# Attention of a five-stage hybrid kernel: row sums applied on GpSimd, and the turned probabilities copied by two engines in turn

## The chip, the cores and the metric

The kernel runs on one core of a Trainium2 chip. The metric is the device time of one execution in microseconds (us); three runs of the kernel before took 451.34, 451.69 and 456.78 us, median 451.69. Engines are named as the profile names them: PE is the matrix engine, PEld its weight loads, DVE is VectorE, ACT is ScalarE, POOL is GpSimd, SP issues the transfers.

## The reference

A (2, 16, 16, 64) tensor goes through six blocks in float32: an edge attention with a small MLP, a rotary self-attention, a second self-attention, a mixture of 8 experts, a six-layer selective scan, and a last expert block. The change touches the second and third block. Both are plain softmax attention over N = 256 tokens, for B = 2 batches and 8 heads, so 16 heads each:

```
scores = q @ k^T                      # 256 x 256 for each head
p      = exp(scores - rowmax)         # row sums are kept beside it
p      = p / rowsum
out    = p @ v                        # then the output projection
```

In the rotary block a head is 8 wide; in the second attention it is 64 wide.

## The kernel before, in words

All engines run their own program, written out by hand, in the order of the code; semaphores alone tie them together, and an engine waits in place. There is no scheduler.

Both attentions use the same loop, `attention(base, ...)`, written once for each engine; `base` is 0 for the rotary block and 16 for the second. A head i has two halves a of 128 query rows. Its scores lie in one of four PSUM banks, its probabilities in one of two SBUF slots (`probs`, slot i % 2), its transposed probabilities in one of four (`probsT`).

For head i, in order of its data:

- PE, line 369 (rotary) or 419 (second): the scores of a pair of heads, 8 products in all.
- DVE, line 785: `tensor_reduce`, the negated row maximum, 128x512 from PSUM.
- ACT, line 1110: `activation` Exp, two of 128x256, each with its row sum read out behind it.
- DVE, line 790: `reciprocal` of the two sums.
- DVE, line 793: two `tensor_scalar` of 128x256 that multiply the probabilities by it, in place.
- PE, line 351: four 128x128 transposes into PSUM bank 6 or 7.
- ACT, line 1117 (the profile shows it under line 1069, the helper `copy`): the copy of the 128x512 transposed ones to `probsT`.
- PE, line 379 (rotary) or 431 (second): the products with v, 8 for a pair of heads.
- DVE, line 819, in the second attention alone: the pair's output taken out of PSUM (`take_values`).

The order on each engine is what matters. PE's loop over pairs p runs: scores of pair p+1, transposes of head 2p, values of pair p-1, transposes of head 2p+1. DVE's loop over heads runs: maximum of head i, then reciprocal and products of head i-1, and after an odd head the take-out. ACT's runs: exponentials of head i, then the copy of head i-1.

On POOL the four query masks `qm` (line 1314, a 128x256 product with a column of `lane_mask` each) are made ahead of the rotary attention; the first score products wait for two of them and for `roped` (DVE, line 770). Behind them on POOL stand eight 128x256 `tensor_scalar` (line 1318) that scale the experts' weights, and small preparations of the first scan layer (lines 1325 to 1336). Between the two attentions DVE and ACT run a layer norm (lines 653 to 671 and 663), and PE the projections.

Of the kernel before, what the change touches and what calls it, by code (L numbers as in the profile page):

```python
# [15 lines left out]
ALU = mybir.AluOpType  # L16
# [3 lines left out]
P = 128  # L20
# [4 lines left out]
H8 = 8  # L25
# [51 lines left out]
def hybrid(nc, x, const, w0, w1, w2, w3, w5, wm, rows, out):  # L77
    ctx = ExitStack()
    with ctx:
# [175 lines left out]
        def _(pe):  # L255
# [78 lines left out]
            def attention(base, score_ops, value_ops):  # L334


                n = B * H8 // 2
                for p in range(-1, n + 1):
                    if p + 1 < n:
                        if p >= 1:  # L340
                            pe.wait_ge(sem("h_exp"), 2 * base + 4 * p)
                        score_ops(p + 1)
                    for t in range(2):
                        i = 2 * p + t
                        if 0 <= p < n:
                            pe.wait_ge(sem("h_norm"), 2 * base + 2 * i + 2)
                            if i >= 2:
                                pe.wait_ge(sem("h_pT"), base + i - 1)
                            for a in range(2):
                                for m in range(2):  # L350
                                    last = pe.transpose(PS[:, 6 + t, m * N + a * P:m * N + (a + 1) * P],  # L351
                                                        probs[:, t, a, m * P:(m + 1) * P], ident)
                            last.then_inc(sem("h_t"), 1)
                        if t == 0 and p >= 1:
                            pe.wait_ge(sem("h_pT"), base + 2 * p)
                            value_ops(p - 1).then_inc(sem("h_av"), 1)

            def r_scores(p):
# [288 lines left out]
        def _(v):  # L647
# [131 lines left out]
            def attention(base, after_pair):  # L779

                n = B * H8
                for i in range(n + 1):
# [4 lines left out]
                    if i >= 1:  # L787
                        j = i - 1
                        v.wait_ge(sem("h_exp"), 2 * base + 2 * j + 2)
                        v.reciprocal(rowinv[:, j], rowsum[:, j]).then_inc(sem("h_inv"), 1)  # L790
                        v.wait_ge(sem("h_inv"), base + j + 1)
                        for a in range(2):
                            v.tensor_scalar(probs[:, j % 2, a], probs[:, j % 2, a], rowinv[:, j, a:a + 1], None,  # L793
                                            ALU.mult).then_inc(sem("h_norm"), 1)
                        if j % 2 and j >= 3:
                            after_pair(j // 2 - 1)
                after_pair(n // 2 - 1)

            attention(0, lambda p: None)
            v.wait_ge(sem("h_av"), B * H8 // 2)  # L800
# [266 lines left out]
        def _(act):  # L1067
# [33 lines left out]
            def attention(base):  # L1101

                n = B * H8
                for i in range(n + 1):
                    if i < n:
# [3 lines left out]
                        for a in range(2):  # L1109
                            act.activation(probs[:, i % 2, a], PS[:, i % 4, a * N:(a + 1) * N], ACT.Exp,  # L1110
                                           bias=rowmax[:, i, a:a + 1], accum_out=rowsum[:, i, a:a + 1])\
                                .then_inc(sem("h_exp"), 1)
                    if i >= 1:
                        act.wait_ge(sem("h_t"), base + i)
                        if i >= 5:
                            act.wait_ge(sem("h_av"), base // 2 + (i - 5) // 2 + 1)
                        copy(probsT[:, (i - 1) % 4].rearrange("p a n -> p (a n)"), PS[:, 6 + (i - 1) % 2])\
                            .then_inc(sem("h_pT"), 1)

            attention(0)  # L1120
# [154 lines left out]
        def _(pool):  # L1275
# [35 lines left out]
            pool.wait_ge(sem("r_rope"), 1)  # L1311
            pool.wait_ge(sem("lanes"), 3)
            for k in range(4):
                pool.tensor_scalar(qm[:, k], roped[:, 0], lane_mask[:, k:k + 1], None, ALU.mult).then_inc(sem("r_qm"), 1)

            pool.wait_ge(sem("ld_w3"), 16)
            for e in range(NE):
                pool.tensor_scalar(w1g[:, e * HID2:(e + 1) * HID2], W3.of(w3t, "w1")[:, e * HID2:(e + 1) * HID2],
# [103 lines left out]

            prep_weights(0, 0, 0)
            prep_rates(0, 0, 0)
            pool.wait_ge(sem("ln_aggr"), 5 * NG)
            pool.tensor_scalar(lnv[:, 8], mv[:, 5, :, 1], 1.0 + EPS, EPS * EPS, ALU.mult, ALU.add).then_inc(sem("u0_rate"), 1)  # L1426
            pool.wait_ge(sem("u0_rate"), 1)
# [112 lines left out]
```

## Time and profile before

The profiled execution took 455.09 us, with a span of 453.3 us; the three runs above have their median 3.4 us lower. Busy shares over the whole span:

| engine | busy us | share |
|---|---|---|
| PE | 347.9 | 77% |
| DVE | 330.4 | 73% |
| ACT | 251.1 | 55% |
| POOL | 214.1 | 47% |

The scan from about 185 us on takes more than half the span. The rotary attention runs from about 57 to 92 us, the second from about 108 to 143 us. A share over the span says little about these two stretches; the timeline (start, duration, engine, line, operation, then in brackets how long the engine had been idle and who ended that) and the windows are the views to read them by. In the chain of waits over the whole span, PE's transposes of line 351 have 4% and DVE's products of line 793 have 2%.

### The profile page before, as it was taken

Reading aid. Unit: us, or ns where it says so; the run is one execution under the profiler, and the core shown is the slowest. Engines: PE = TensorE matmul, PEld = TensorE weight load, DVE = VectorE, ACT = ScalarE, POOL = GpSimd, SP = SyncE. Lnnn points to the kernel's source line nnn. Section 1 sums busy time; section 2 is a strip of 40 time slices with the busy share of each in tenths; the row PEclk is TensorE's granted clock in tenths of the full one; section 3 lists DMA queues with packets and bytes.
Section 4 is the critical chain, followed back from the end, with each engine's and each line's share of the span. In section 5 each row is a group of like instructions: output and inputs, shape, how many; then the busy total and the mean of one; then the engine's idle time right before and its main releaser. Section 6 shows DMA issues by size and latency. Waiting matters only on the chain.

```text
span 453.3 us, 5620 instructions
## 1 busy us (share of the span) xinstructions
PE 347.9 (77%) x1700; PEld 237.5 (52%) x1700; DVE 330.4 (73%) x547; ACT 251.1 (55%) x681; POOL 214.1 (47%) x224
## 2 busy tenths in 40 slices
PE   4884579866997798538898888888889798886483
PEld 2483345444555543315665656656566465664352
DVE  2994577637683613238999899989997999799663
ACT  2311047822783462367687586767867768584061
POOL 1750190000000000158888787887897788776000
PEclk9895568967799599558999899899998998998768
DMA  7700000000000000050524506416144142340000
GB/s 254 330 1 0 1 0 2 1 0 1 1 1 1 0 1 0 0 188 1 188 69 157 187 3 226 135 52 217 38 157 175 50 187 64 125 180 8 1 0 12
DMA packets 10400, 34.16 MB, mean 75 GB/s; under 512 B 2200, under 2 KB 2568, under 8 KB 10248
## 3 DMA queue, kind: packets, MB, share of 16 engines
q1 hardware_dynamic: 10376, 33.88, 20.7%
q8 instruction: 11, 0.18, 0.2%
q14 instruction: 13, 0.11, 0.1%
HBM read 33.49 MB, written 0.38 MB: 75 GB/s over the span
## 4 chain that ended last, share of the span: by engine, by line
PE 49%; DVE 31%; ACT 11%; issue 5%; POOL 1%; DMA 1%; SPq 0%; DVEq 0%; ACTq 0%; POOLq 0%
PE PS L557 15%; DVE big L965 8%; PE PS L351 4%; PE PS L268 3%; ACT PS L1209 3%; PE PS L536 3%; DVE big L953 3%; DVE big L972 3%; PE PS L431 2%; PE PS L520 2%; PE PS L369 2%; PE PS L379 2%; ACT sg L1172 2%; PE PS L479 2%; DVE big L793 2%
## 5 line engine op out<-in xcount | busy, mean ns | idle before, releaser
L965 DVE TENSOR_TENSOR_SCAN big<-PS,big 128x1024 f32<-128x1024 f32 x48 | 109.3, 2285 | 1.7 <-POOL big L1393 1.4
L557 PE MATMUL PS<-big,cst 128*128 128x256 f32 x384 | 95.9, 407 | 0.0
L1209 ACT ACTIVATE PS<-dt,amat 128x255 f32<-128x255 f32 x192 | 79.7, 463 | 25.5 <-DVE dt L937 21.6
L1393 POOL TENSOR_TENSOR big<-dtu,big 128x1024 f32<-128x1024 f32 x36 | 84.3, 2356 | 6.5 <-DVE dtu L940 6.5
L557 PEld LDWEIGHTS PS<-big,cst 128*128 128x128 f32 x384 | 76.8, 205 | 14.9 <-issue 3.7
L1069 ACT ACTIVATE big<-PS 128x512 f32<-128x512 f32 x43 | 25.5, 597 | 36.1 <-PE PS L351 12.8
L972 DVE TENSOR_TENSOR big<-big,PS 128x1024 f32<-128x1024 f32 x36 | 43.8, 1217 | 0.9
L1426 POOL TENSOR_SCALAR lnv<-mv 128x4 f32<-128x4 f32 x1 | 0.4, 419 | 87.5 <-DVE mv L656 87.5
L1110 ACT ACTIVATE big<-PS,big 128x256 f32<-128x256 f32 x64 | 29.5, 471 | 15.0 <-DVE big L785 15.0
L536 PE MATMUL PS<-stack,pick_b 96*128 96x256 bf16 x144 | 23.0, 284 | 17.9 <-DVE big L972 10.2
L351 PE MATMUL PS<-cst,big 128*128 128x128 f32 x128 | 24.2, 319 | 6.7 <-DVE big L793 6.7
L1401 POOL TENSOR_TENSOR big<-big 128x1024 f32<-128x1024 f32 x12 | 28.3, 2360 | 1.1 <-DVE big L965 1.1
L785 DVE TENSOR_REDUCE big<-PS 128x2 f32<-128x512 f32 x32 | 21.7, 684 | 7.5 <-PE PS L369 5.0
L351 PEld LDWEIGHTS PS<-cst,big 128*128 128x128 f32 x128 | 15.5, 157 | 20.2 <-DVE big L793 16.8
L536 PEld LDWEIGHTS PS<-stack,pick_b 96*128 96x128 bf16 x144 | 11.4, 99 | 27.8 <-DVE big L972 13.6
L1075 ACT ACTIVATE lnv<-mv,eps_t 128x4 f32<-128x4 f32 x7 | 2.1, 297 | 40.6 <-DVE mv L656 40.6
L1379 POOL TENSOR_TENSOR big<-big,quad_t 128x256 f32<-128x256 f32 x24 | 14.2, 613 | 15.9 <-ACT big L1195 15.9
L793 DVE TENSOR_SCALAR big<-big 128x256 f32<-128x256 f32 x64 | 20.6, 363 | 1.1
L1195 ACT ACTIVATE big<-PS,quad_t 128x256 f32<-128x256 f32 x48 | 18.8, 474 | 0.4
L1165 ACT ACTIVATE ht<-PS,wmt 64x256 f32<-64x256 f32 x24 | 11.2, 469 | 11.6 <-PE PS L502 11.3
L548 PE MATMUL PS<-cst 128*128 128x256 f32 x66 | 17.4, 402 | 0.0
L516 PE MATMUL PS<-uc,wmt 128*112 128x256 f32 x24 | 8.7, 447 | 9.9 <-DVE uc L910 9.9
(273 smaller groups left out, 681.2 us busy)
## 6 DMA issues: line engine op xcount, KB each, us to landing
big<-spill SPq DMA_DIRECT2D x48, 512.0 KB, 5.5
wmt<-in_wm SPq DMA_DIRECT2D x6, 418.0 KB, 3.2
w3t<-in_w SPq DMA_DIRECT2D x1, 1588.0 KB, 13.1
w2t<-in_w SPq DMA_DIRECT2D x1, 896.0 KB, 9.9
cst<-in_const SPq DMA_DIRECT2D x1, 848.0 KB, 7.7
w5t<-in_w SPq DMA_DIRECT2D x1, 812.0 KB, 14.6
w0t<-in_w SPq DMA_DIRECT2D x1, 416.5 KB, 3.7
w1t<-in_w SPq DMA_DIRECT2D x1, 385.0 KB, 8.2
```

The source lines that it names most:

```text
L351: last = pe.transpose(PS[:, 6 + t, m * N + a * P:m * N + (a + 1) * P], probs[:, t, a, m * P:(m + 1) * P], ident)
L536: last = pe.matmul(PS[:, 4 + c, s * N:(s + 1) * N], pick_b[0:96, col:col + 1].to_broadcast([96, P]), stack[b][0:96], start=True, stop=True)
L557: last = pe.matmul(yps, ident, hc[:, g, s], start=False, stop=(g == NSG - 1 and s == SG - 1))
L785: v.tensor_reduce(rowmax[:, i], PS[:, i % 4].rearrange("p (a m) -> p a m", a=2), AX.X, ALU.max, negate=True).then_inc(sem("h_max"), 1)
L793: v.tensor_scalar(probs[:, j % 2, a], probs[:, j % 2, a], rowinv[:, j, a:a + 1], None, ALU.mult).then_inc(sem("h_norm"), 1)
L965: v.tensor_tensor_scan(flat(hst[g][:]), flat(da[g % 2]), flat(dbu[:, g]), 0.0, ALU.mult, ALU.add).then_inc(sem("m_h"), 1)
L972: v.tensor_tensor(hc[:, g], hst[g][:], BCv, ALU.mult).then_inc(sem("m_hc"), 1)
L1069: copy = lambda dst, src, **kw: act.activation(dst, src, ACT.Copy, **kw)
L1110: act.activation(probs[:, i % 2, a], PS[:, i % 4, a * N:(a + 1) * N], ACT.Exp, bias=rowmax[:, i, a:a + 1], accum_out=rowsum[:, i, a:a + 1])\
L1209: one = act.activation(da[g % 2][:, n, 1:N], dt[b][:, 1:N], ACT.Exp, scale=amat[k][:, col:col + 1])
L1393: pool.tensor_tensor(dbu[:, g], dtu[b][:].unsqueeze(1).to_broadcast([P, SG, N]), bsp[b][:, SG * (g - 1):SG * g], ALU.mult).then_inc(sem("m ...
L1401: pool.tensor_tensor(hc[:, 1], hst[1][:], csp[b][:], ALU.mult).then_inc(sem("m_hc_pool"), 1)
```

## The change

Four things change, all in the attention loops and on POOL:

1. The two `tensor_scalar` of a head on DVE are gone. POOL makes one `tensor_tensor` over both halves, 128x512, with the reciprocal broadcast, in place (a new function `attention` in POOL's program).
2. The copy of the transposed probabilities is ACT's for even heads (semaphore h_pT) and DVE's for odd heads (h_pTo, a new function `odd_turned`). DVE makes it behind the reciprocal of the next even head.
3. The take-out of a pair's values on DVE comes one pair later than before.
4. The four query masks are `tensor_tensor` with a broadcast column in place of `tensor_scalar`.

```diff
--- before.py
+++ after.py
@@ -343,16 +343,17 @@
                     for t in range(2):
                         i = 2 * p + t
                         if 0 <= p < n:
-                            pe.wait_ge(sem("h_norm"), 2 * base + 2 * i + 2)
-                            if i >= 2:
-                                pe.wait_ge(sem("h_pT"), base + i - 1)
+                            pe.wait_ge(sem("h_norm"), base + i + 1)
+                            if p >= 1:
+                                pe.wait_ge(sem("h_pTo" if t else "h_pT"), base // 2 + p)
                             for a in range(2):
                                 for m in range(2):
                                     last = pe.transpose(PS[:, 6 + t, m * N + a * P:m * N + (a + 1) * P],
                                                         probs[:, t, a, m * P:(m + 1) * P], ident)
                             last.then_inc(sem("h_t"), 1)
                         if t == 0 and p >= 1:
-                            pe.wait_ge(sem("h_pT"), base + 2 * p)
+                            pe.wait_ge(sem("h_pT"), base // 2 + p)
+                            pe.wait_ge(sem("h_pTo"), base // 2 + p)
                             value_ops(p - 1).then_inc(sem("h_av"), 1)
 
             def r_scores(p):
@@ -788,13 +789,20 @@
                         j = i - 1
                         v.wait_ge(sem("h_exp"), 2 * base + 2 * j + 2)
                         v.reciprocal(rowinv[:, j], rowsum[:, j]).then_inc(sem("h_inv"), 1)
-                        v.wait_ge(sem("h_inv"), base + j + 1)
-                        for a in range(2):
-                            v.tensor_scalar(probs[:, j % 2, a], probs[:, j % 2, a], rowinv[:, j, a:a + 1], None,
-                                            ALU.mult).then_inc(sem("h_norm"), 1)
-                        if j % 2 and j >= 3:
-                            after_pair(j // 2 - 1)
+                        if j % 2 == 0 and j >= 2:
+                            odd_turned(base, j - 1)
+                            if j >= 4:
+                                after_pair(j // 2 - 2)
+                odd_turned(base, n - 1)
+                after_pair(n // 2 - 2)
                 after_pair(n // 2 - 1)
+
+            def odd_turned(base, j):
+
+                v.wait_ge(sem("h_t"), base + j + 1)
+                if j >= 4:
+                    v.wait_ge(sem("h_av"), base // 2 + (j - 4) // 2 + 1)
+                v.tensor_copy(probsT[:, j % 4].rearrange("p a n -> p (a n)"), PS[:, 7]).then_inc(sem("h_pTo"), 1)
 
             attention(0, lambda p: None)
             v.wait_ge(sem("h_av"), B * H8 // 2)
@@ -1110,11 +1118,11 @@
                             act.activation(probs[:, i % 2, a], PS[:, i % 4, a * N:(a + 1) * N], ACT.Exp,
                                            bias=rowmax[:, i, a:a + 1], accum_out=rowsum[:, i, a:a + 1])\
                                 .then_inc(sem("h_exp"), 1)
-                    if i >= 1:
+                    if i % 2:
                         act.wait_ge(sem("h_t"), base + i)
                         if i >= 5:
                             act.wait_ge(sem("h_av"), base // 2 + (i - 5) // 2 + 1)
-                        copy(probsT[:, (i - 1) % 4].rearrange("p a n -> p (a n)"), PS[:, 6 + (i - 1) % 2])\
+                        copy(probsT[:, (i - 1) % 4].rearrange("p a n -> p (a n)"), PS[:, 6])\
                             .then_inc(sem("h_pT"), 1)
 
             attention(0)
@@ -1311,8 +1319,16 @@
             pool.wait_ge(sem("r_rope"), 1)
             pool.wait_ge(sem("lanes"), 3)
             for k in range(4):
-                pool.tensor_scalar(qm[:, k], roped[:, 0], lane_mask[:, k:k + 1], None, ALU.mult).then_inc(sem("r_qm"), 1)
-
+                pool.tensor_tensor(qm[:, k], roped[:, 0], lane_mask[:, k:k + 1].to_broadcast([P, N]), ALU.mult).then_inc(sem("r_qm"), 1)
+
+            def attention(base):
+
+                for j in range(B * H8):
+                    pool.wait_ge(sem("h_inv"), base + j + 1)
+                    pool.tensor_tensor(probs[:, j % 2], probs[:, j % 2], rowinv[:, j].unsqueeze(2).to_broadcast([P, 2, N]),
+                                       ALU.mult).then_inc(sem("h_norm"), 1)
+
+            attention(0)
             pool.wait_ge(sem("ld_w3"), 16)
             for e in range(NE):
                 pool.tensor_scalar(w1g[:, e * HID2:(e + 1) * HID2], W3.of(w3t, "w1")[:, e * HID2:(e + 1) * HID2],
@@ -1422,6 +1438,7 @@
 
             prep_weights(0, 0, 0)
             prep_rates(0, 0, 0)
+            attention(B * H8)
             pool.wait_ge(sem("ln_aggr"), 5 * NG)
             pool.tensor_scalar(lnv[:, 8], mv[:, 5, :, 1], 1.0 + EPS, EPS * EPS, ALU.mult, ALU.add).then_inc(sem("u0_rate"), 1)
             pool.wait_ge(sem("u0_rate"), 1)
```

PE's program, rotary attention, from the scores of the third pair on (line 351 the transposes, 369 and 370 the scores, 379 and 380 the values; the brackets name the semaphores waited for). Before:

```order
L369 MATMUL PS<-big 128x256 [waits r_qm,h_exp]
L369 MATMUL PS<-big 128x256 x3
L351 MATMUL PS<-cst,big 128x128 [waits h_pT,h_norm]
L351 MATMUL PS<-cst,big 128x128 x3
L379 MATMUL PS<-big 32x256 [waits h_pT]
L379 MATMUL PS<-big 32x256 x3
L351 MATMUL PS<-cst,big 128x128 [waits h_pT,h_norm]
L351 MATMUL PS<-cst,big 128x128 x3
L369 MATMUL PS<-big 128x256 [waits r_qm,h_exp]
```

And now:

```order
L370 MATMUL PS<-big 128x256 [waits r_qm,h_exp]
L370 MATMUL PS<-big 128x256 x3
L351 MATMUL PS<-cst,big 128x128 [waits h_pT,h_norm]
L351 MATMUL PS<-cst,big 128x128 x3
L380 MATMUL PS<-big 32x256 [waits h_pTo,h_pT]
L380 MATMUL PS<-big 32x256 x3
L351 MATMUL PS<-cst,big 128x128 [waits h_pTo,h_norm]
L351 MATMUL PS<-cst,big 128x128 x3
L370 MATMUL PS<-big 128x256 [waits r_qm,h_exp]
```

No instruction of PE moves; only the semaphores change: the values wait for two copies, each of another engine, and the transposes of an odd head wait for h_pTo.

DVE's program in the same stretch (785 and 786 the maximum, 790 and 791 the reciprocal, 793 the products, 805 the new copy). Before:

```order
L785 TENSOR_REDUCE big<-PS 128x2 [waits h_score]
L790 RECIPROCAL big<-big 128x2 [waits h_exp]
L793 TENSOR_SCALAR big<-big 128x256 [waits h_inv]
L793 TENSOR_SCALAR big<-big 128x256
L785 TENSOR_REDUCE big<-PS 128x2 [waits h_score]
L790 RECIPROCAL big<-big 128x2 [waits h_exp]
L793 TENSOR_SCALAR big<-big 128x256 [waits h_inv]
L793 TENSOR_SCALAR big<-big 128x256
```

And now:

```order
L786 TENSOR_REDUCE big<-PS 128x2 [waits h_score]
L791 RECIPROCAL big<-big 128x2 [waits h_exp]
L786 TENSOR_REDUCE big<-PS 128x2 [waits h_score]
L791 RECIPROCAL big<-big 128x2 [waits h_exp]
L805 COPY big<-PS 128x512 [waits h_t]
L786 TENSOR_REDUCE big<-PS 128x2 [waits h_score]
```

The products are gone, and in every second round a copy stands ahead of the next maximum.

POOL's program from the query masks on. Before (1314 the masks, 1318 the experts' weights):

```order
L1314 TENSOR_SCALAR big<-big,lane_mask 128x256 [waits lanes,r_rope]
L1314 TENSOR_SCALAR big<-big,lane_mask 128x256 x3
L1318 TENSOR_SCALAR big<-w3t 128x256 [waits ld_w3]
L1318 TENSOR_SCALAR big<-w3t 128x256 x7
L1325 TENSOR_TENSOR hbias<-wmt,half_t 128x1 [waits ld_wm0]
L1326 TENSOR_TENSOR wcv<-wmt 128x256
L1334 TENSOR_TENSOR amat<-zero_t,alog 128x16 [waits m_alog]
L1336 TENSOR_TENSOR dmat<-cst,wmt 128x128
```

And now (1322 the masks, 1328 the new products, 1334 the experts' weights):

```order
L1322 TENSOR_TENSOR big<-big,lane_mask 128x256 [waits lanes,r_rope]
L1322 TENSOR_TENSOR big<-big,lane_mask 128x256 x3
L1328 TENSOR_TENSOR big<-big 128x512 [waits h_inv] x16
L1334 TENSOR_SCALAR big<-w3t 128x256 [waits ld_w3]
L1334 TENSOR_SCALAR big<-w3t 128x256 x7
L1341 TENSOR_TENSOR hbias<-wmt,half_t 128x1 [waits ld_wm0]
L1342 TENSOR_TENSOR wcv<-wmt 128x256
L1350 TENSOR_TENSOR amat<-zero_t,alog 128x16 [waits m_alog]
L1352 TENSOR_TENSOR dmat<-cst,wmt 128x128
L1328 TENSOR_TENSOR big<-big 128x512 [waits h_inv] x16
```

The experts' weights and the preparations move behind the sixteen products of the rotary attention, and sixteen more follow them.

## Rows read from the trace of the kernel before

**Rows 1.** The page, granted clock of PE in 40 slices, tenths.

```profile
PEclk9895568967799599558999899899998998998768
```

**Rows 2.** Windows inside the two attentions: stretch, length, busy by engine, PEclk.

```profile
72.00:88.00 16.00, 15.13 (x114) 8.80 (x112) 13.41 (x40) 14.89 (x50) 0.00 (x0) 1.00 0.00 1
121.00:138.00 17.00, 15.38 (x112) 9.19 (x111) 14.39 (x44) 14.49 (x49) 0.00 (x0) 1.00 0.00 0
```

**Rows 3.** Timeline of one pair, rotary attention: start, duration, engine, line.

```profile
76.32 0.65 PE L351 MATMUL PS<-cst,big 128*128 128x128 f32 x4
76.90 1.13 PE L369 MATMUL PS<-big 32*128 32x256 f32 x8
77.96 0.66 PE L351 MATMUL PS<-cst,big 128*128 128x128 f32 x4
78.06 0.69 DVE L785 TENSOR_REDUCE big<-PS 128x2 f32<-128x512 f32 x1 [0.27 <-PE PS L369]
78.55 1.06 PE L379 MATMUL PS<-big 128*32 128x256 f32 x8
...
78.67 0.15 DVE L790 RECIPROCAL big<-big 128x2 f32<-128x2 f32 x1
78.86 0.62 DVE L793 TENSOR_SCALAR big<-big 128x256 f32<-128x256 f32 x2
79.15 0.47 ACT L1110 ACTIVATE big<-PS,big 128x256 f32<-128x256 f32 x1
79.54 0.66 PE L351 MATMUL PS<-cst,big 128*128 128x128 f32 x4
...
80.20 0.17 DVE L790 RECIPROCAL big<-big 128x2 f32<-128x2 f32 x1
```

**Rows 4.** Chain of waits of one pair, second attention, in order of time.

```profile
125.01 1.04 PE PS L431 x8
...
126.07 0.42 DVE big L819
126.50 0.60 DVE big L785
...
127.20 0.63 DVE big L793 x2
```

**Rows 5.** Timeline, transposes of heads 4 and 14, both attentions.

```profile
71.52 0.66 PE L351 MATMUL PS<-cst,big 128*128 128x128 f32 x4
...
87.52 0.66 PE L351 MATMUL PS<-cst,big 128*128 128x128 f32 x4 [0.87 <-DVE big L793]
...
120.84 0.66 PE L351 MATMUL PS<-cst,big 128*128 128x128 f32 x4 [0.20 <-DVE big L793]
...
138.42 0.65 PE L351 MATMUL PS<-cst,big 128*128 128x128 f32 x4 [1.26 <-DVE big L793]
```

**Rows 6.** POOL's groups by line: count, busy us, mean ns, idle before.

```profile
L1379 POOL TENSOR_TENSOR big<-big,quad_t 128x256 f32<-128x256 f32 x24 | 14.2, 613 | 15.9 <-ACT big L1195 15.9
L1297 POOL TENSOR_TENSOR big<-big 128x512 f32<-128x512 f32 x8 | 8.5, 1103 | 8.7 <-DVE big L698 8.7
L1318 POOL TENSOR_SCALAR big<-w3t 128x256 f32<-128x256 f32 x8 | 7.4, 950 | 0.0
L1303 POOL TENSOR_TENSOR big<-big 128x2048 f32<-128x2048 f32 x1 | 5.9, 5868 | 1.6 <-ACT big L1089 1.6
L1314 POOL TENSOR_SCALAR big<-big,lane_mask 128x256 f32<-128x256 f32 x4 | 3.6, 928 | 19.7 <-DVE big L770 19.7
```

**Rows 7.** Timeline ahead of the rotary attention: masks, roped, first scores.

```profile
54.97 0.42 DVE L770 TENSOR_TENSOR big<-big 128x256 f32<-128x256 f32 x1
...
55.51 2.74 POOL L1314 TENSOR_SCALAR big<-big,lane_mask 128x256 f32<-128x256 f32 x3 [19.67 <-DVE big L770]
...
56.48 0.69 DVE L770 TENSOR_TENSOR big<-big 128x256 f32<-128x256 f32 x1
...
57.49 0.70 PE L369 MATMUL PS<-big 32*128 32x256 f32 x4 [0.98 <-POOL big L1314]
```

## The prediction, made before the changed kernel ran

> **What bounds the kernel now.** I read the windows first, since the change lives in two stretches of some 34 us each. In both, PE, DVE and ACT are all nearly full: 15.13, 13.41 and 14.89 us busy of 16 in the rotary attention, and much the same in the second one [rows 2]. So no single engine's share tells what a pair of heads costs; the order between them does, and that is read from the timeline of one pair [rows 3].
>
> The pair takes 3.22 us there: the transposes of an odd head start at 76.32, those of the next odd head at 79.54. The loop that fills it is this. PE passes from the transposes to the next pair's scores (76.90, 0.58 later), DVE starts the first maximum at 78.06 (1.16), the reciprocal at 78.67 (0.61), the two products at 78.86 (0.19), and PE the transposes at 79.54 (0.68): the sum is 3.22. The maximum is in it because DVE takes head i's maximum ahead of head i-1's reciprocal. PE is close behind as a bound of its own: 0.58 to the scores, 1.06 to the even transposes, 0.59 to the values, 0.99 to the odd ones [rows 3], also 3.22. ACT is not a bound although it is 93% busy.
>
> In the second attention the chain of waits goes another way: values 1.04, take-out 0.42, maximum 0.60, products 0.63 and the transposes behind them [rows 4]. Between the transposes of heads 4 and 14 lie five pairs: 17.58 us, 3.52 each; in the rotary attention 16.00, 3.20 each [rows 5]. The pairs ahead of head 4 run at a lower granted clock [rows 1].
>
> **What the change does, part by part.**
>
> *The products go to POOL.* DVE's start-to-start time of 0.68 from the products to the transposes goes, and so does the 0.19 between reciprocal and products. In their place come the reciprocal 0.15 [rows 3], a hand-over to POOL, one product of 128x512, and a hand-over to PE. POOL's nearest row is its 128x512 `tensor_tensor` with broadcast operands, 1.10 us; twice the 128x256 one with a broadcast column, 2 x 0.61 = 1.23, is the upper end, and 5.87 us for 2048 elements, or 1.47 for 512, the far one [rows 6]. I take 1.10: same size, same kind. Hand-overs: roped ends at 54.97 + 0.42 = 55.39 and POOL starts at 55.51, 0.12; the second mask ends at 55.51 + 2 x 0.91 = 57.34 and PE starts at 57.49, 0.15 at most [rows 7]. From DVE's products to PE it is 0.06 (78.86 + 0.62 to 79.54). I take 0.12 twice, with 0.06 as the lower end.
>
> The odd loop becomes 0.58 + 1.16 + 0.61 + 0.15 + 0.12 + 1.10 + 0.12 = 3.84 us. Nothing that the change removes from DVE or ACT is in it except the products themselves. The copy on DVE stands ahead of this maximum, but the scores come later than it ends: reciprocal 0.15, copy 0.69 (as the maximum, of the same size) and take-out 0.42 end 1.26 us behind the even head's exponentials, in time for it, and the maximum waits for the scores as today (idle 0.27 <-PE, rows 3).
>
> There is a second loop, through ACT, for even heads: transposes and copy to the next exponential 79.15 - 77.96 = 1.19, exponential to reciprocal 1.05 (79.15 to 80.20) [rows 3], then 0.15 + 0.12 + 1.10 + 0.12: 3.73. Today it has 1.19 + 1.05 and 0.87 of DVE, 3.11, and is hidden. The longer one rules, 3.84, and PE's own 3.22 is hidden behind both.
>
> - Rotary attention: 5 x 3.84 = 19.2 for the 16.00 of today, **+3.2**. Ahead of head 4 PE runs back to back at the lower clock, which hides the longer hand-over: 0.
> - Second attention: 19.2 for 17.58, **+1.6**. The take-out leaves the chain, since it now comes a pair later; that is why this attention loses less. At its start the first transposes are later by (0.15 + 0.12 + 1.10 + 0.12) - 0.87 = 0.6, of which PE at the low clock hides a part: **+0.3** (0 to 0.6).
> - The tail of each: POOL's last product ends 1.10 behind the one before, and PE's values take 0.99 of that anyway: 0.1 at most, taken as nothing.
>
> *The copies in turn.* ACT loses eight copies of 0.60 in each attention and DVE gets them at a similar price. Neither is the bound in the loops above: nothing gained.
>
> *The experts' weights on POOL move behind the rotary attention.* The eight cost 7.4 us [rows 6], with the preparations 9; they start about 92 us and end about 101, ahead of the second attention's first reciprocal (110.9 today plus the shift), so nobody waits for them. But they now lie beside the layer norm, where two DVE products read two SBUF operands each. The row for this is roped: its DVE operation took 0.42 alone and 0.69 while POOL worked on a mask [rows 7], 0.27 more. Two of them: **+0.5** (0 to 1.9, the latter if each waits for a whole 0.95 of a POOL product). The Trainium skill, SBUF — State Buffer, "Who interferes with whom", calls the shared port of the two engines an exclusive lock held for a whole instruction; by that rule the term would be the 1.9. The same section says that a VectorE instruction with at most one SBUF input, outside the two-port modes, does not contend, by which the attention loops with their maxima and PSUM copies stay free of it; no row of before has these side by side with a POOL product of two operands in SBUF for a whole loop.
>
> *The masks.* 0.93 becomes 0.61 [rows 6]; two are waited for, 0.6 less, but the scores also wait for roped, which ends at 57.17, so at most 0.32: **-0.3**.
>
> Sum: 3.2 + 1.6 + 0.3 + 0.5 - 0.3 = +5.3 us. The profiled execution took 455.09; with the change it would take 460.4. The median of the three runs is 3.4 lower, 451.69, and gives **457.0 us**, 1.2% more. A difference under about 2% (9 us) counts as no change for this measurement.
>
> **The rivals.**
>
> *A slower product on POOL, and slower than before by the bound.* If DVE's work beside it holds the product up, so that it costs the 1.47 us of the far row, ten full-clock pairs lose another 0.37 each and the starts 0.3 each: 461 us. It decides above 1.45 us a product. For it: the one row; against it: eight instructions of the same size with a mean of 1.10 [rows 6], with DVE at work beside them as well.
>
> *PE falls to the lower clock.* PE waits longer in each pair, 0.6 us of 3.84. The pairs at the low clock take about twice the PE time, some 2 us more each, so this decides from two pairs on; five pairs give 467. Against it: the windows of both attentions show the granted clock at 1.00 with PE waiting for DVE in each pair [rows 2], the second with pairs of 3.52. The Trainium skill, TensorE: Matmul & The Clock Gate, "Part 4: PE-mode transpose", says that transposes do not count as PE busy in the same way; by it the idle share would be larger than it looks, and this case likelier. The rows at 1.00, where by the code 8 of a pair's 24 matmuls are transposes, speak for the full level.
>
> *The products were not on the path.* If PE's order bounds both attentions at 3.22 a pair, POOL's product is hidden and the lighter DVE and ACT win what there is: 0 in the rotary one, 5 x 0.3 = 1.5 in the second, 0.3 from the masks, less 0.5 beside the layer norm: 450.4. For it: PE's own sum is as long as the loop. Against it: the idle time ahead of the transposes ends with DVE's products, by name, in both attentions [rows 5], and 0.6 us come into that very place. This is as far as it can get faster: no more than 0.4%, because PE's 3.22 stays.
>
> **How the numbers follow.** My forecast 0.66, the slower product 0.14, the lower clock 0.06, the hidden products 0.12, and 0.02 for something else. The forecast's own range: below, hand-overs of 0.06 take 10 x 0.12 = 1.2 off and no contention 0.5 more, 455; above, a product of 1.23 adds 1.3 and the lock 1.4, 460. The range that should hold the time 8 times in 10 reaches over the slower product, to 462, and down to 452 for a part of the hidden products; it leaves out the clock and most of that case. Faster by over 2% would need 442.7, which no case reaches: 0.02. Slower by over 2% is 460.7: the clock, most of the slower product and an edge of the forecast, 0.20. The rest, 0.78, is no change.
>
> **What would show it.** In the rotary attention, transposes of odd heads 3.84 us apart, and POOL's products 1.10 each; the second attention at the same pace, no longer slower than the rotary one. The idle time ahead of line 351 should be ended by POOL's new line, about 0.6 us in a pair; ACT should show idle time where it had none. The layer norm's products beside line 1334 should take more than 0.42. The prediction is wrong if a pair stays near 3.2, if POOL's product is above 1.3, or if PEclk drops below 1.00 inside the loops.

## The result

Twenty runs of the changed kernel have their median at 457.77 us (456.14 to 459.41), twenty of the kernel before at 452.20 us (450.44 to 456.78). The ratio is 1.0103, with a 95% interval of 1.0078 to 1.0128: slower by 1%, clear of the scatter, and inside the 2% that the text ahead calls no change. The forecast was 457.0 us, with a range of 452 to 462. Here and below a ratio is of the fast runs alone, those within 1.5% of the fastest of the same kernel, while the medians are of all runs.

The runs of before are spread over 6 us, eleven of them at 450.4 to 452.3 and six at 454.9 to 456.8; those of the changed kernel lie within 3.3 us. The profiled executions, which the following lines compare, took 455.09 us (span 453.3) and 459.11 us (span 457.3), 4.0 us apart, where the medians are 5.6 apart.

The page of the changed kernel: the busy times, the granted clock, POOL's new group of products, and the idle time ahead of PE's transposes.

```profile
PE 348.9 (76%) x1700; PEld 237.7 (52%) x1700; DVE 320.5 (70%) x499; ACT 243.3 (53%) x665; POOL 246.0 (54%) x256
...
PEclk9895557987999789557999899998998998998767
...
L1328 POOL TENSOR_TENSOR big<-big 128x512 f32<-128x512 f32 x32 | 33.2, 1041 | 43.3 <-DVE big L791 43.3
...
L351 PE MATMUL PS<-cst,big 128*128 128x128 f32 x128 | 23.2, 310 | 9.0 <-POOL big L1328 8.8
```

DVE has 10 us less work and ACT 8 us less than before, and the kernel is slower all the same: POOL's 32 products of 1.04 us have come into the place where PE waits.

One pair of the rotary attention, from the timeline (start, duration, engine, line; idle time and its releaser in brackets), to be held against [rows 3]:

```profile
78.68 0.66 PE L351 MATMUL PS<-cst,big 128*128 128x128 f32 x4 [0.40 <-POOL big L1328]
78.88 0.17 DVE L791 RECIPROCAL big<-big 128x2 f32<-128x2 f32 x1 [0.78 <-ACT big L1118]
79.12 1.04 POOL L1328 TENSOR_TENSOR big<-big 128x512 f32<-128x512 f32 x1 [0.49 <-DVE big L791]
79.27 1.13 PE L370 MATMUL PS<-big 32*128 32x256 f32 x8
79.38 0.69 DVE L805 COPY big<-PS 128x512 f32<-128x512 f32 x1 [0.33 <-PE PS L351]
79.44 0.47 ACT L1118 ACTIVATE big<-PS,big 128x256 f32<-128x256 f32 x1 [0.59 <-PE PS L351]
...
80.33 0.66 PE L351 MATMUL PS<-cst,big 128*128 128x128 f32 x4
80.43 0.69 DVE L786 TENSOR_REDUCE big<-PS 128x2 f32<-128x512 f32 x1 [0.36 <-PE PS L370]
...
81.04 0.15 DVE L791 RECIPROCAL big<-big 128x2 f32<-128x2 f32 x1
81.11 0.67 DVE L786 TENSOR_REDUCE big<-PS 128x2 f32<-128x512 f32 x1
81.27 1.04 POOL L1328 TENSOR_TENSOR big<-big 128x512 f32<-128x512 f32 x1 [1.11 <-DVE big L791]
```

From the odd head's transposes at 78.68: scores 79.27, maximum 80.43, reciprocal 81.04, product 81.27, and the next odd transposes at 82.37. The steps are 0.59, 1.16, 0.61, 0.23 and 1.10, in all 3.69 us. The chain of waits names the same engines in the same order, and repeats every 3.69 us; in the second attention it reads alike from 122.46 on, where [rows 4] had the take-out in it:

```profile
79.34 1.11 PE PS L370 x8
80.45 0.67 DVE big L786
81.12 0.08 DVE big L791
81.20 0.07 issue
81.27 1.05 POOL big L1328
82.32 0.04 issue
82.37 0.66 PE PS L351 x4
```

**Where the 4.0 us between the two profiled executions went.** The stretches are cut at the same instructions in both traces; the starts for before are in [rows 5] and [rows 7] or in its timeline.

| stretch | before | after | difference |
|---|---|---|---|
| start to the first rotary scores | 57.49 | 57.00 | -0.49 |
| to head 4's transposes | 14.03 | 15.23 | +1.20 |
| to head 14's transposes | 16.00 | 19.05 | +3.05 |
| to the copy of the outputs (801, now 809) | 4.02 | 4.23 | +0.21 |
| to the second attention's first scores | 16.19 | 16.36 | +0.17 |
| to head 4's transposes | 13.11 | 11.90 | -1.21 |
| to head 14's transposes | 17.58 | 18.01 | +0.43 |
| to the end of the second attention's sum (824, now 832) | 8.45 | 8.59 | +0.14 |
| to POOL's line 1426, now 1443 | 37.89 | 37.62 | -0.27 |
| to the end | 268.54 | 269.31 | +0.77 |

Between head 4 and head 14 lie four loops of the odd heads at full clock, from head 5 to head 13. They take 14.75 us for 12.89 in the rotary attention and 14.75 for 14.07 in the second: 1.9 and 0.7, together 2.5 of the 4.0 us. Of the rotary attention's +3.05 the other 1.19 is the step from head 4 to head 5, 2.76 for 1.57, which still ran at the lower clock in the changed kernel. The stretches ahead of head 4 move mostly by the clock. In windows of the changed kernel (stretch, length, busy of PE, PEld, DVE, ACT, POOL, then the granted clock), the rotary attention's first scores lie at the lower level, 1.2 GHz:

```profile
57.00:61.00 4.00, 3.78 (x16) 2.53 (x16) 1.74 (x6) 1.16 (x5) 0.99 (x2) 0.50 0.00 0
61.00:72.00 11.00, 9.77 (x40) 5.79 (x40) 4.36 (x11) 5.72 (x22) 5.16 (x5) 0.50 0.00 0
...
115.30:121.00 5.70, 3.18 (x22) 2.15 (x24) 3.50 (x9) 3.39 (x14) 3.72 (x4) 0.96 0.00 0
```

and in the same windows of before they do not, while the ramp of the second attention does:

```profile
57.00:61.00 4.00, 2.00 (x16) 1.62 (x16) 2.42 (x7) 1.65 (x7) 4.00 (x6) 0.93 0.00 0
61.00:72.00 11.00, 10.03 (x44) 6.01 (x44) 6.90 (x19) 6.26 (x22) 6.40 (x8) 0.55 0.00 1
...
111.70:117.70 6.00, 5.71 (x24) 3.63 (x25) 4.08 (x13) 3.39 (x13) 0.00 (x0) 0.50 0.00 0
```

So the first scores started 0.49 us earlier and took 3.78 us for 2.00: the first maximum came 0.48 later (59.11 for 58.63). In the second attention it was the other way: nearly full level from 115.3 on for 0.50 before, and 1.2 us gained. Two executions can't tell how often each falls; the traces of the experiments say more, below.

The layer norm between the attentions, on the timeline of the changed kernel, and its second product in the one before:

```profile
99.74 0.42 DVE L672 TENSOR_TENSOR Y<-X,mv 128x256 f32<-128x256 f32 x1
...
100.17 0.74 POOL L1342 TENSOR_TENSOR wcv<-wmt 128x256 f32<-128x256 f32 x1
...
100.37 0.81 DVE L664 TENSOR_TENSOR Y<-Y,rstd 128x256 f32<-128x256 f32 x1 [0.21 <-ACT rstd L1088]
```

```profile
96.40 0.43 DVE L663 TENSOR_TENSOR Y<-Y,rstd 128x256 f32<-128x256 f32 x1 [0.21 <-ACT rstd L1080]
```

Its second product took 0.81 beside a POOL product of two SBUF operands, and 0.43 before. Its first took 0.42 although POOL worked on the last of the experts' weights until 100.07.

### The profile page after: what moved, and what is told of

It reads as the page before. It is cut to its first block, busy times and chain, and to the rows that moved or that the text cites. A ratio compares the mean times of both kernels' runs of the same rounds, so it can differ in the third digit from the quotient of the medians.

```text
span 457.3 us, 5598 instructions
## 1 busy us (share of the span) xinstructions
PE 348.9 (76%) x1700; PEld 237.7 (52%) x1700; DVE 320.5 (70%) x499; ACT 243.3 (53%) x665; POOL 246.0 (54%) x256
## 4 chain that ended last, share of the span: by engine, by line
PE 46%; DVE 28%; ACT 10%; issue 7%; POOL 6%; DMA 1%; SPq 0%; DVEq 0%; POOLq 0%; ACTq 0%
PE PS L558 13%; DVE big L973 7%; PE PS L351 4%; PE PS L268 3%; POOL big L1328 3%; ACT PS L1217 3%; PE PS L537 3%; DVE big L961 3%; PE PS L370 2%; DVE big L980 2%; PE PS L521 2%; PE PS L480 2%; DVE small L722 2%; PE PS L420 2%; ACT sg L1180 1%
## 5 line engine op out<-in xcount | busy, mean ns | idle before, releaser
L1328 POOL TENSOR_TENSOR big<-big 128x512 f32<-128x512 f32 x32 | 33.2, 1041 | 43.3 <-DVE big L791 43.3
L1077 ACT ACTIVATE big<-PS 128x512 f32<-128x512 f32 x27 | 15.9, 597 | 38.1 <-PE PS L351 14.2
L351 PE MATMUL PS<-cst,big 128*128 128x128 f32 x128 | 23.2, 310 | 9.0 <-POOL big L1328 8.8
L791 DVE RECIPROCAL big<-big 128x2 f32<-128x2 f32 x32 | 5.2, 162 | 17.8 <-ACT big L1118 17.7
```

The source lines that it names most:

```text
L1328: pool.tensor_tensor(probs[:, j % 2], probs[:, j % 2], rowinv[:, j].unsqueeze(2).to_broadcast([P, 2, N]), ALU.mult).then_inc(sem("h_norm"), 1)
```

## The experiments

The theory under test: the pace is set by the loop of the odd heads, scores, maximum, reciprocal, product, transposes, with POOL's product in it in full. Each verdict is first the distance between odd heads' transposes in the steady part, which in most versions is the same in every pair to 0.01 us, and then the time, whose intervals are 0.7 to 1.5% wide. Medians of before are given where they differ, since each version was timed beside runs of its own of the kernel before.

**Products alone.** The kernel before, with the products moved to POOL as in the change, the experts' weights behind them, and all else left:

```diff
-                        v.wait_ge(sem("h_inv"), base + j + 1)
-                        for a in range(2):
-                            v.tensor_scalar(probs[:, j % 2, a], ...)
+                    pool.tensor_tensor(probs[:, j % 2], probs[:, j % 2], rowinv...)
```

> One part alone on the kernel before: the products go to GpSimd (with the later place of the experts' weights), the copies stay on ScalarE, the take-out stays where it was, the masks stay. My theory (the odd heads' loop scores, maximum, reciprocal, product, transposes sets the pace): rotary pairs 3.69 us as in the changed kernel; in the second attention the take-out, which waits for the values, holds the next maximum and reciprocal, so that a pair takes about 4.0 in place of 3.69. In all 1 to 2 us slower than the changed kernel, about +6 us on before. Rival (taking copies off ScalarE is what keeps the changed kernel at 3.69): rotary pairs above 3.69, by up to 0.25, half of a copy's 0.50.

Measured: rotary pairs 3.69 (72.75, 76.44, 80.13, 83.81), second attention 3.99 (125.06, 129.04, 133.03), 460.46 us, ratio 1.0198 (1.0163 to 1.0232). The pace is as forecast. The time is more than that: +7.3 us by the medians (453.14 for before) and +7.4 to +10.5 by the ratio, where about +6 was forecast; the pairs don't account for the rest. The chain of waits of its second attention:

```profile
124.11 1.04 PE PS L431 x8
...
125.17 0.42 DVE big L815
125.60 0.60 DVE big L785
126.19 0.08 DVE big L790
126.28 0.07 issue
126.34 1.05 POOL big L1316
127.40 0.04 issue
127.44 0.65 PE PS L351 x4
```

The values and the take-out stand in front of the maximum, and POOL's product behind it. With the copies all on ACT the rotary pace is 3.69 as well: copying in turn gives that attention nothing, and what the change saves against this version in the second one is 0.30 us a pair. That it is the take-out's later place and not the copy follows from the chain, which has no copy in it.

**Copies alone.** The changed kernel with the products back on VectorE (take-out late, masks new):

```diff
+                        for a in range(2):
+                            v.tensor_scalar(probs[:, j % 2, a], probs[:, j % 2, a], rowinv[:, j, a:a + 1], ...)
-            attention(0)          # in GpSimd's program, and attention(B * H8)
```

> The other part alone: the products stay on VectorE (two of 128x256 a head), the copies are made in turn, the take-out comes a pair later, the masks are two-operand products. My theory: VectorE's own work becomes the pace: per head 1.50 from maximum to maximum as before, twice, and a copy of 0.65: 3.65 a pair in the rotary attention, and with the take-out 0.38 about 4.0 in the second: +2 and +2.5 us, in all about 4 us above before. Rival (the kernel before was held by ScalarE's 93%, so taking four copies in eight off it helps): not slower than before.

Measured: pairs of 3.34 on average in the rotary attention (73.46 to 86.83 for four) and 3.57 in the second, 452.99 us, ratio 1.0011 (0.9971 to 1.0050). The pairs are longer than before by 0.12 and 0.05 us, but the time is the same within the interval, where I had forecast +4 us: in time the rival's outcome came, though not its reason. Windows of 16 and 17 us in the two attentions, columns as above:

```profile
72.00:88.00 16.00, 15.19 (x112) 8.70 (x112) 15.33 (x44) 12.03 (x43) 0.00 (x0) 1.00 0.00 2
121.00:138.00 17.00, 15.10 (x110) 9.34 (x112) 16.65 (x49) 12.11 (x44) 0.00 (x0) 1.00 0.00 0
```

VectorE is busy 15.33 of 16 and 16.65 of 17 us. In the second attention its own work is the pace: the chain of waits from 121 to 136.8 us names no other engine. In the rotary attention the chain repeats every 6.67 us, two pairs, and passes from VectorE through PE's transposes and scores and ACT's exponentials, so VectorE is not alone there. ACT, down from 14.89 to 12.03 us of 16, held neither. But the 1.50 us a head that I had read from maximum to maximum held waiting time, so I forecast 3.65 and 4.0. This version has the later take-out and the new masks in it too, so it doesn't price the copies alone; it shows that the three together are no gain.

**Odd reciprocal ahead of the even maximum.** One swap on VectorE in the changed kernel:

```diff
-                    if i < n:
-                        v.wait_ge(sem("h_score"), base + i + 1)
-                        v.tensor_reduce(rowmax[:, i], ...)
+                    if i < n and (i % 2 or i == 0):
+                        top(i)
                     ... reciprocal of head i - 1 ...
+                        if i < n and i % 2 == 0:
+                            top(i)
```

> The changed kernel with one swap on VectorE: the reciprocal of an odd head stands ahead of the maximum of the next even head. My theory: the wait for the next scores and the maximum leave the odd loop, and the even heads' loop through ScalarE (transposes and copy to exponential 1.19, exponential to reciprocal 1.05, to the product 0.24, product 1.04, hand-over 0.06: 3.58) sets the pace: pairs 3.58 in place of 3.69, 0.9 us less over eight pairs. Rival (GpSimd's two products and TensorE's order bound the pair, whatever DVE's order): pairs stay at 3.69. Second rival (the swap puts the maximum behind ScalarE's exponentials and makes a loop of its own): pairs above 3.69.

Measured: pairs of 3.57 to 3.58 in both attentions (73.47, 77.04, 80.62, 84.19), 457.39 us, ratio 1.0108 (1.0056 to 1.0160). The pace fell to the 3.58 of the even heads' loop, as forecast from its parts. PE now waits for POOL at the even heads' transposes and no longer at the odd ones (line 1334 is POOL's product here):

```profile
75.47 0.66 PE L351 MATMUL PS<-cst,big 128*128 128x128 f32 x4 [0.28 <-POOL big L1334]
...
79.04 0.66 PE L351 MATMUL PS<-cst,big 128*128 128x128 f32 x4 [0.28 <-POOL big L1334]
```

Between the two lie, start to start, the exponentials at 76.65, the reciprocal at 77.70 and the product at 77.95: 1.18, 1.05, 0.25 and 1.09, in all 3.57. The chain of waits takes in part another way of the same length, through both of VectorE's maxima. The forecast gain in time, 0.9 us, can't be told from none.

**Even copy behind the next exponentials.** One swap on ScalarE in the changed kernel:

```diff
-                    if i % 2:
-                        act.wait_ge(sem("h_t"), base + i)
-                        copy(probsT[:, (i - 1) % 4]..., PS[:, 6])
+                    if i >= 2 and i % 2 == 0:
+                        act.wait_ge(sem("h_t"), base + i - 1)
+                        copy(probsT[:, (i - 2) % 4]..., PS[:, 6])
```

> The changed kernel with one swap on ScalarE: the copy of an even head's transposed probabilities stands behind the next even head's exponentials. My theory: it shortens only the even loop (3.58 to 3.09), which is hidden behind the odd one, so pairs stay at 3.69 and the time stays within 0.5 us of the changed kernel. Rival (ScalarE's chain is on the path): pairs get shorter by up to 0.5.

Measured: 3.68 to 3.69 (72.71, 76.40, 80.08, 83.77), 457.61 us, ratio 1.0129 (1.0094 to 1.0164). Pairs and time stayed, as forecast: shortening the hidden loop is worth nothing.

**Both swaps.** The two edits above together.

> Both swaps at once. My theory: both GpSimd loops fall to about 3.1, below TensorE's own order of 3.22 to 3.26 a pair, which then sets the pace: 0.45 less in eight full-clock pairs, 3.5 us less than the changed kernel, 1 to 2 us above before. Rival (GpSimd's product stays on the path): pairs stay above 3.5 and the time above 455.5.

Measured: pairs of 3.34 and 3.23 in turn in the rotary attention (71.76, 75.10, 78.33, 81.66, 84.89), 3.29 on average in the second; 453.82 us, ratio 1.0014 (0.9979 to 1.0050). The pace came near the forecast 3.22 to 3.26 and the time within the forecast 1 to 2 us above before; the reason is another. The chain of waits:

```profile
79.09 1.03 ACT big L1124 x4
...
80.14 0.17 DVE big L795
80.31 0.60 DVE big L786
...
81.30 0.65 ACT big L1124 x3
81.95 0.42 ACT big L1083
...
82.41 1.03 ACT big L1124 x4
```

Exponentials of the odd head, reciprocal, maximum of the even head, its exponentials, the copy: a loop of ScalarE and VectorE, the one I had named as the second rival of the first swap, and not TensorE's order. In the steady pairs POOL's product is out of the chain with both swaps, and with neither alone. So the product on POOL no longer sets the pace once the order around it leaves room. That is not yet free: this version has the later take-out and the new masks in it, and a version with those two alone, below, lies 0.6% under the kernel before where this one lies 0.14% above it.

**The product split.** GpSimd's product in two halves of 128x256:

```diff
-                    pool.tensor_tensor(probs[:, j % 2], probs[:, j % 2], rowinv...to_broadcast([P, 2, N]), ALU.mult)
+                    for a in range(2):
+                        pool.tensor_tensor(probs[:, j % 2, a], ..., rowinv[:, j, a:a + 1].to_broadcast([P, N]), ALU.mult)
```

> The changed kernel with GpSimd's product in two halves of 128x256 (0.61 each by the masks' and the scan's rows, 1.23 together, 0.19 more than the 1.04 of the one). My theory: the product is in the loop of every odd head in full, so a pair takes 3.88 in both attentions and the kernel 0.19 x 8 and two starts, 1.9 us, more than the changed one: about 459.5. Rival (the product is partly hidden): pairs longer by less than 0.1.

Measured: 3.83 or 3.84 a pair (74.65, 78.48, 82.32, 86.15), 460.53 us, ratio 1.0174 (1.0112 to 1.0236). Its chain shows the pair of products at 1.20 where the one had 1.05:

```profile
83.26 1.20 POOL big L1329 x2
```

The time is 2.8 us above the changed kernel's median, where 1.9 was forecast; their intervals overlap. 0.15 more on POOL is 0.14 to 0.15 more in each pair: the product is in the loop in full. Two such instructions back to back are 1.19 us and not 2 x 0.61, which is why the pair is not the 3.88 of the forecast.

**The experts' weights early.** The changed kernel with line 1334's eight products ahead of the masks:

> The changed kernel with the experts' weights moved on GpSimd ahead of the query masks, where GpSimd waits for roped. My theory: the layer norm between the attentions gets back the 0.38 us of its second product; but VectorE's layer norms ahead of the rotary attention now lie beside the eight products and lose about as much for each product with two SBUF operands (some six of them, up to 0.4 each): -0.4 and +0.5 to +2. Rival (the port costs nothing that matters): the same time within 0.3.

Measured: the layer norm's second product 0.42 again, but `roped`'s first operation starts at 55.43 for 54.98, 0.45 later. Of that 0.14 was there before POOL began the eight (line 732 at 36.28 for 36.14), and 0.32 are two VectorE products beside them, lines 676 and 680, at 0.58 for 0.42 each; pairs 3.68; 457.74 us, ratio 1.0103 (1.0030 to 1.0175). The same time as the changed kernel: what the one layer norm gets back, 0.39, another loses, 0.32.

**The take-out later, the masks, and both.** Two parts of the change that touch neither product nor copy, on the kernel before:

```diff
-                        if j % 2 and j >= 3:
-                            after_pair(j // 2 - 1)
+                        if j % 2 == 0 and j >= 4:
+                            after_pair(j // 2 - 2)
+                after_pair(n // 2 - 2)
                 after_pair(n // 2 - 1)
...
-                pool.tensor_scalar(qm[:, k], roped[:, 0], lane_mask[:, k:k + 1], None, ALU.mult)
+                pool.tensor_tensor(qm[:, k], roped[:, 0], lane_mask[:, k:k + 1].to_broadcast([P, N]), ALU.mult)
```

The take-out alone:

> The kernel before with the take-out one pair later and nothing else. My theory: the values leave the second attention's chain, a pair falls from 3.52 to the 3.25 or so of TensorE's order: 5 pairs, 1.3 us less than before. Rival (the take-out costs its 0.4 on VectorE wherever it stands): no difference.

Again, with more runs:

> The same kernel as the one with the later take-out alone, in more rounds, since its interval was 1.2% wide. Theory: 1.3 us, 0.3% below before, with the masks' share missing. Rival: no difference in time although the pairs are shorter.

The masks alone:

> The kernel before with the masks alone as two-operand products. The version with take-out and masks was 0.6% below before in 17 timed rounds' worth of runs, the one with the take-out alone was not clear of it, so the masks would have to carry the difference. My theory: their own work gives 0.3 to 0.5 us (0.1%), which is not to be told from none, so the 0.6% is the sum of both with the scatter of the runs: ratio 0.997 to 1.001. Rival: earlier first scores change where the clock's low stretches fall, and that is worth more than the work: ratio about 0.994.

Both:

> The kernel before with the two parts of the change that touch neither the products nor the copies: take-out one pair later, masks as two-operand products. My theory: 1.3 us from the take-out and 0.3 to 0.5 from the masks, in all about 1.7 us below before, unless the earlier scores run at the lower clock as they did in the changed kernel (first scores 0.49 earlier, first maximum 0.48 later), which would leave 1 us or less. Rival: no difference.

Again, with more runs:

> The same kernel as the one with take-out and masks alone, timed once more in more rounds beside before, since that ratio lay only just clear of one. Theory: again 0.4 to 0.9% below before. Rival (the clock's ramps of those executions made it): an interval that takes in 1.

| version | second attention's pair | median, us | before beside it | ratio to before |
|---|---|---|---|---|
| take-out | 3.25 | 455.04 | 452.01 | 1.0001 (0.9944 to 1.0059) |
| take-out, more runs | 3.25 | 451.41 | 453.18 | 1.0007 (0.9970 to 1.0043) |
| masks | 3.52 | 454.79 | 454.00 | 1.0001 (0.9966 to 1.0036) |
| take-out and masks | 3.25 | 449.73 | 452.01 | 0.9941 (0.9898 to 0.9983) |
| take-out and masks, more runs | 3.25 | 450.68 | 453.18 | 0.9939 (0.9903 to 0.9976) |

The pace of the second attention does what was forecast, 3.25 for 3.52, and five pairs of that are 1.3 us or 0.3%. The take-out's own intervals hold both that and nothing. The masks alone came as forecast, with no difference, and their rival, a ratio of about 0.994, lies outside the interval. The two parts together have ratios 0.6% below before in both sets of runs, with intervals clear of 1; it is the one version here that comes out ahead of both kernels. Only the second set is firm: over all ten runs of the first the mean is 452.25 us, against 452.64 for before, and over all runs of the second 451.07 against 453.40. In its chain of waits only PE is left:

```profile
125.20 1.01 PE PS L431 x8
126.21 0.59 PE PS L351 x4
126.80 1.06 PE PS L419 x8
```

What stays open: 0.6% is 2.7 us, and the two parts by their work give 1.3 and 0.3 to 0.5 us. The runs of these kernels fall into groups up to 8 us apart (of the first ten of both parts together, six lie at 448.4 to 449.9 and three at 457.8 to 459.2), so part of the ratio can be where the clock's low stretches fell. The traces point there: in all four with the later take-out on the kernel before, the stretch from the second attention's first scores to head 4's transposes took 10.55 to 10.65 us, with the granted clock at 1.00 from 4 us on; it took 13.11 in before, with the clock at 0.50 from 112 to 116 us, and 11.86 with the masks alone. Whether the take-out brings this about is not shown, and no run here holds the clock fixed.

For the change as a whole this means that its +1.0% is made of parts of both signs. Its later take-out and masks, alone on the kernel before, come to about -0.6%, so the product on POOL with the copies in turn comes to about +1.6%, if the parts add up; the version with the products alone lies 2.0% above before.

## Why the prediction was right, and where it was off

**The loop** was right: the odd heads' loop with the maximum in it sets the pace, POOL's product takes the place of DVE's, both attentions run alike. Splitting the product, swapping reciprocal and maximum, and the products-alone version each gave the pace that these loops say. **Its size** was 3.84 and measured 3.69: the product took 1.04 for 1.10, and the two hand-overs 0.08 (81.19 to 81.27) and 0.06 (82.31 to 82.37) for 0.12 each. I had taken mine from [rows 7], where a weight load at 57.46 stands between the mask and PE's start at 57.49; the lower end that I had named, 0.06, was about the value.

**Rotary, +3.2**: measured +3.05, and that is luck in part. Between head 4's and head 14's transposes lie four odd loops, not five: head 4 to 5 took 2.76 at the lower clock, four loops 14.75, head 13 to 14 1.54. At full clock the first of these takes 1.72, as in the second attention, and the stretch would have come to 18.01, only 2.0 above before. The loop too many and the low clock cancelled.

**Second attention, +1.6 and +0.3**: measured +0.43 and -1.21. This is the step that failed. The same count of whole loops, without a low clock to fill the gap: 1.72 + 14.75 + 1.54 = 18.01 for my 19.2. In the start the first transposes did come later, 4.75 us behind the first scores for 4.06, 0.69 where I had 0.6; but behind them the granted clock stood near the full level in this execution, 0.96 from 115.3 on, and gave back 1.9. Nothing of mine had that in it.

**The masks, -0.3**: the scores started 0.49 earlier, more than the "at most 0.32" of the prediction, which had held the end of roped fixed. Beside the new masks roped itself took 0.45, for 0.69 in [rows 7] beside a `tensor_scalar`:

```profile
55.48 2.51 POOL L1322 TENSOR_TENSOR big<-big,lane_mask 128x256 f32<-128x256 f32 x4 [19.64 <-DVE big L771]
...
56.49 0.45 DVE L771 TENSOR_TENSOR big<-big 128x256 f32<-128x256 f32 x1
```

In this execution the gain was lost at once to the clock, and the masks alone show no difference in time.

**The layer norm, +0.5**: +0.38, one product of the two, and not the one that the prediction named. The product beside line 1334, which should have taken more than 0.42, took 0.42; the one of 0.81 stood beside line 1342. That stretch as a whole grew by 0.17 only, since the projections behind it ran 0.23 shorter in this execution (5.21 for 5.44).

By the Trainium skill, SBUF — State Buffer, "Who interferes with whom", a VectorE instruction with two SBUF inputs contends with a GpSimd instruction that reads SBUF, under an exclusive lock. The rows bear that out in part. The product of 0.81 began when POOL's 0.74 had 0.54 left, took 0.38 longer than in the kernel before and ended 0.27 after it; and the mask that began while roped ran took 0.79 where the other three took 0.61. But the product beside line 1334 lost nothing, and of the five such products beside the eight `tensor_scalar` of 0.95 in the run with the experts' weights early, two lost nothing and three 0.16 to 0.19. No product here waited for a whole POOL instruction, and the measurement decides: nothing came near the 1.9. In the loops, where by the same section a VectorE instruction with at most one SBUF input, outside the two-port modes, leaves POOL alone, the 32 products take 1.040 to 1.042 us each, whatever VectorE does; there rule and trace agree.

**The sum**: +5.3 forecast; the medians give +5.6, the interval of the ratio +3.5 to +5.8, and the profiled pair +4.0. Of the 4.8 that the prediction gave to ten steady loops, the profiled pair shows 2.5 in the eight that there are. The rest of its +4.0 lies mostly in stretches that move with the clock or, like the +0.77 behind both attentions, were not followed up. Errors of both signs are in the sum (too long a loop, one loop too many; a lower clock at the first scores and from head 4 to 5), so the mechanism was right, and that the total came within 0.3 us of the medians' difference is luck.

**The rivals.** The slower product: no, 1.04. The lower clock inside the loops: no, windows of 76 to 90 and 123 to 140 us have the granted clock at 1.00. PE's wait for POOL's product was also shorter than the 0.6 us forecast: 0.40 in a rotary pair and 0.16 to 0.37 in one of the second attention. The Trainium skill (TensorE: Matmul & The Clock Gate, "Part 4: PE-mode transpose") says that transposes do not count as PE busy in the same way; the case that this made likelier did not come, with 8 transposes among a pair's 24 matmuls. The hidden products: no as the change stands; with both swaps made they are out of the chain, and a pair takes 3.29.

## What to carry to other kernels

An engine that is 93% busy need not be the pace: follow one item from an instruction to its next occurrence, across engines, and add up start to start. Work moved to an idle engine costs its full time there plus two hand-overs if the loop waits for it, and then the order of the neighbours on the in-order engines is the first thing to try. Count whole loops between the marks, and take the ends apart.

## What the runs showed of the hardware

- POOL's `tensor_tensor` with a broadcast column took 0.61 us for 256 columns and 1.04 for 512; two of 256 back to back took 1.19.
- The hand-over from VectorE to GpSimd was 0.08 us and from GpSimd to TensorE 0.06, about as from VectorE to TensorE [rows 3].
- A VectorE product of 128x256 with two SBUF operands took 0.81 us beside one POOL `tensor_tensor` and 0.45 beside another, 0.42 to 0.61 beside POOL's `tensor_scalar` in the changed kernel and with the experts' weights early, 0.69 beside one in [rows 7], and 0.42 alone.
- The same sixteen score products took 2.00 us in a window with a granted clock of 0.93 and 3.78 us in one with 0.50. Of the ten profiled executions with the new masks they took 2.00 in seven and 3.78 in three; the three began at 57.00, 57.04 and 57.12 us, and one that began at 57.03 took 2.00, so neither the new masks nor the start alone decides it. A few tenths won ahead of such a stretch can be lost in it.
